# A kernel of two graph layers on eight cores: turned copies placed apart, three loaded tiles, layer two in four pieces

## What was changed

The tiles that are loaded a second time are now those of row groups 4, 5 and 6 (row blocks 6 to 11) by the last chunk, three and not four; group 3's two strips (rows 4 and 5) are transposed on TensorE as the others. The turned copies of rows 8 to 11 by columns 12 to 15 are written to quad (0, 1) and no longer over their source, and buffers that lay there move. The input x for the products comes in three parts and not in two, the last two later. Layer two's second pair of chunks is cut into pieces of 2, 1 and 1 blocks of 128 columns of each chunk, where it was 3 and 1. `y` is copied and transposed in halves, the second into the gate's banks. The last piece is stored from ScalarE's queue. The orders of all engines are new; of the order strings only the ends are shown.

```diff
@@ -125,8 +125,8 @@
             _at += P * _size
-X_PARTS = [(0, 4), (4, NB)]
-X_AFTER = [max(n for n, load in enumerate(LOADS) if load[0][0] == g) for g in range(len(X_PARTS))]
+X_PARTS, X_GROUPS = [(0, 4), (4, 8), (8, NB)], (0, 2, 4)
+X_AFTER = [max(n for n, load in enumerate(LOADS) if load[0][0] == g) for g in X_GROUPS]
 TILE_NEEDS = {t: 16 * len([load for load in LOADS if load[0] == t]) for t in TILES}
@@ -151,8 +151,8 @@
-LOADED_ROWS, LOADED_COLS = (1, 2), NC_ - 1
-LOADED_TILES = [(g, LOADED_COLS) for g in range(NGR) if quad_group(g) in LOADED_ROWS]
+LOADED_GROUPS, LOADED_COLS = (4, 5, 6), NC_ - 1
+LOADED_TILES = [(g, LOADED_COLS) for g in LOADED_GROUPS]
 LOADED_STRIPS = [n for n, (m, c) in enumerate(STRIPS) if (group_of(m), c) in LOADED_TILES]
@@ -193,45 +193,47 @@
 PE_ORDER = """
...
-    strip33 gate33 turn5.6 turn4.7 gate34 gate35 own6 prod8.1 prod8.0 prod9.1 turn5.7 gate36 gate37 strip36
-    strip37 turn5.8 prod10.1 prod11.1 own7 turn6.7 strip38 gate38 turn7.8 prod11.0 strip39 own8 turn6.8 gate39
-    prod9.0 prod13.0 prod10.0 prod12.0 prod15.0 prod14.0 prod13.1 y0 prod14.1 prod12.1 prod15.1 layer0.0
-    layer1.0 y1 layer2.0 layer3.0 layer0.1 layer1.1 layer4.0 layer5.0 layer6.0 layer7.0 layer8.0 layer9.0
-    layer10.0 layer11.0 layer2.1 layer12.0 layer13.0 layer14.0 layer15.0 layer3.1 layer4.1 layer5.1 layer6.1
-    layer7.1 layer8.1 layer9.1 layer10.1 out0 layer11.1 layer12.1 layer13.1 layer14.1 layer15.1 layer0.2
-    layer1.2 layer2.2 out1 layer3.2 layer4.2 layer5.2 layer6.2 layer7.2 layer8.2 layer9.2 layer10.2 layer11.2
-    layer12.2 layer13.2 layer14.2 layer15.2 out2
+    turn4.7 gate32 strip32 prod6.0 strip33 gate33 gate34 turn4.8 turn5.7 gate35 prod8.1 prod8.0 prod9.1 gate36
+    own6 turn5.8 strip36 gate37 strip37 turn6.7 turn6.8 strip38 gate38 prod10.0 prod11.1 own7 gate39 turn7.8
+    strip39 own8 prod10.1 prod11.0 prod9.0 prod13.0 prod12.0 prod14.0 prod15.0 prod12.1 y0 prod15.1 prod14.1
+    prod13.1 layer0.0 layer1.0 y1 layer2.0 layer3.0 layer0.1 layer1.1 layer4.0 layer5.0 layer2.1 layer6.0
+    layer7.0 layer8.0 layer9.0 layer10.0 layer11.0 layer12.0 layer13.0 layer14.0 layer15.0 layer3.1 layer4.1
+    layer5.1 out0 layer6.1 layer7.1 layer8.1 layer9.1 layer10.1 layer11.1 layer12.1 layer13.1 layer14.1
+    layer15.1 layer0.2 layer1.2 layer2.2 layer3.2 out1 layer4.2 layer5.2 layer6.2 layer7.2 layer8.2 layer9.2
+    layer10.2 layer11.2 layer12.2 layer13.2 layer14.2 layer15.2 layer0.3 layer1.3 layer2.3 layer3.3 layer4.3
+    layer5.3 out2 layer6.3 layer7.3 layer8.3 layer9.3 layer10.3 layer11.3 layer12.3 layer13.3 layer14.3
+    layer15.3 out3
 """
...
-    turn6.8 gate39 y0 y1 out0 out1 out2
+    own8 y0 y1 out0 out1 out2 out3 store0
...
-    center7 scale6 scale7 norm0 norm1 last0 norm2 last1 last2
+    scale6 scale7 norm0 norm1 last0 last1 norm2 norm3 last2 last3
...
@@ -281,12 +283,16 @@
+TURNED_APART = (2, 3)
 Z_STEPS = 2
 LN1_BLOCKS = 2
 LN1_PARTS = [(c, q, q + LN1_BLOCKS) for c in range(NC_) for q in range(0, G, LN1_BLOCKS)]
 LN1_STEPS = 3 * LN1_BLOCKS + 1
-PIECES = [(0, 0, G), (1, 0, G - 1), (1, G - 1, G)]
+PIECES = [(0, 0, G), (1, 0, 2), (1, 2, 3), (1, 3, G)]
 def ln2_steps(piece):
@@ -338,8 +344,9 @@
         x1 = z1[:, :, 1:Z1]
-        y2_bank = [acc[:, 0, :], acc[:, 1, :], kt[:, 0, :]]
-        yn2_bank = [wt[:, 0, :], wt[:, 1, :], kt[:, 1, :]]
+        y2_bank = [acc[:, 0, :], acc[:, 1, :], gate[:, 0, :], kt[:, 0, :]]
+        yn2_bank = [wt[:, 0, :], wt[:, 1, :], gate[:, 1, :], kt[:, 1, :]]
+        yn_bank = [wt, gate]
         def quad(i, j):
@@ -357,8 +364,9 @@
                "move": later[:, NB * P // 2:NB * P].bitcast(BF16).rearrange("p (n t r) -> p n t r", t=TERMS, r=R)}
-        x_res = quad(0, 1)[:, 0:NB * C].rearrange("p (n c) -> p n c", c=C)
-        y_sb = quad(0, 1)[:, NB * C:].rearrange("p (k m) -> p k m", k=PAIRS)
+        turned_rows = quad_rows(0, 1)
+        x_res = quad(2, 2)[:, 0:NB * C].rearrange("p (n c) -> p n c", c=C)
+        y_sb = quad(0, 3)[:, NB * C:].rearrange("p (k m) -> p k m", k=PAIRS)
         t1 = quad(0, 2)[:, 0:NB * C].rearrange("p (n c) -> p n c", c=C)
@@ -432,14 +440,16 @@
             q = m % G
-            return quad_rows(c, chunk_of(m))[:, :, q * P:(q + 1) * P]
+            rows = turned_rows if (c, chunk_of(m)) == TURNED_APART else quad_rows(c, chunk_of(m))
+            return rows[:, :, q * P:(q + 1) * P]
         def turned_place(g, q):
             r, end = GROUPS[g][0] % G, (GROUPS[g][1] - 1) % G + 1
             if chunk_of(q) == quad_group(g):
                 return quad_rows(chunk_of(q), chunk_of(q))[:, q % G, r * P:end * P]
-            return quad_rows(quad_group(g), chunk_of(q))[:, r:end, q % G * P:(q % G + 1) * P]
+            rows = turned_rows if (quad_group(g), chunk_of(q)) == TURNED_APART else quad_rows(quad_group(g), chunk_of(q))
+            return rows[:, r:end, q % G * P:(q % G + 1) * P]
         def block_of_k(r, q):
@@ -542,10 +552,12 @@
         def pe_y_turned(pe, pair):
-            pe_wait(pe, y_out, pair + 1)
-            for q in range(G):
-                t = pe.transpose(wt[:, pair, q * P:(q + 1) * P], y_sb[:, pair, q * P:(q + 1) * P], ident[:, :])
-            t.then_inc(yn_ready, 1)
+            pe_wait(pe, k_ready, NS)
+            for half in range(2):
+                pe_wait(pe, y_out, 2 * pair + half + 1)
+                for q in range(2 * half, 2 * half + 2):
+                    t = pe.transpose(yn_bank[half][:, pair, q * P:(q + 1) * P], y_sb[:, pair, q * P:(q + 1) * P], ident[:, :])
+                t.then_inc(yn_ready, 1)
         def pe_layer2(pe, m, n):
@@ -553,8 +565,8 @@
                 pe_wait(pe, ones_placed, 1)
-                pe_wait(pe, y_out, pair + 1)
-                if n == 2:
+                pe_wait(pe, y_out, 2 * pair + 2)
+                if n == 3:
                     pe_wait(pe, kt_kept, COPIES_BEFORE[-1])
@@ -632,12 +644,19 @@
             act.wait_ge(product_done, max(products_of(range(NB), [pair]), products_of(range(NB // 2), range(PAIRS))))
-            act.activation(y_sb[:, pair, :], acc[:, pair, :], ACT.Copy).then_inc(y_out, 1)
+            for half in range(2):
+                at = slice(half * CW // 2, (half + 1) * CW // 2)
+                act.activation(y_sb[:, pair, at], acc[:, pair, at], ACT.Copy).then_inc(y_out, 1)
         def act_y2(act, n):
             pair, q0, q1 = PIECES[n]
             act.wait_ge(piece_done, n + 1)
             act.activation(y2_sb[:, pair, q0 * P:q1 * P], y2_bank[n][:, 0:(q1 - q0) * P], ACT.Copy).then_inc(y2_out, 1)
+        def act_store(act):
+            piece = PIECES[-1]
+            act.wait_ge(x2_ready, len(PIECES))
+            act.dma_start(of_piece(out, piece), of_piece(out_sb, piece)).then_inc(out_stored, 16)
         def act_stack(act, n):
@@ -663,6 +682,8 @@
                     act_y2(act, *what)
+                elif kind == "store":
+                    act_store(act)
                 else:
@@ -733,15 +754,15 @@
             t, means = of_chunk(t1, *part), of_chunk(mean_var, *part)
-            yn = wt[:, pair, :].rearrange("p (q h c) -> p q h c", h=2, c=C)[:, q0:q1, h, :]
+            yn = yn_bank[q0 // LN1_BLOCKS][:, pair, :].rearrange("p (q h c) -> p q h c", h=2, c=C)[:, q0:q1, h, :]
             done = n * LN1_STEPS
-            v.wait_ge(yn_ready, pair + 1)
             if n == 0:
                 v.wait_ge(scale_in, 16)
                 v.wait_ge(z_step, NGR * Z_STEPS)
                 v.tensor_scalar(scaled_d[:, :], d_sb[:, :], scale_sb[:, 0:1], None, ALU.mult).then_inc(scaled_ready, 1)
                 v.wait_ge(scaled_ready, 1)
                 v.wait_ge(xres_in, 16)
+            v.wait_ge(yn_ready, 2 * pair + q0 // LN1_BLOCKS + 1)
             for q in range(LN1_BLOCKS):
@@ -894,9 +915,9 @@
             sp.dma_start(scale_sb[:, :], w_scale.to_broadcast([P, 1])).then_inc(scale_in, 16)
-            sp.wait_ge(product_done, products_of(range(2 * G), [0]))
+            sp.wait_ge(product_done, products_of(range(2 * G, 3 * G), [1]))
             sp.dma_start(x_res, x).then_inc(xres_in, 16)
-            for n, piece in enumerate(PIECES):
+            for n, piece in enumerate(PIECES[:-1]):
                 sp.wait_ge(x2_ready, n + 1)
```

More of the change, by code:

```diff
@@ L195 @@
 PE_ORDER = """
[L196 to L200, removed]
@@ L201 @@
-    gate20 prod2.0 own3 gate21 strip22 turn2.3 gate22 turn2.5 strip23 gate23 turn2.4 strip24 gate24 own4 gate25
-    strip25 prod4.1 prod5.1 gate26 turn3.8 gate27 prod5.0 prod4.0 turn3.7 turn2.6 gate28 strip28 gate29 strip29
-    turn3.6 turn3.5 prod6.1 prod7.1 own5 turn4.5 gate30 gate31 turn4.8 strip32 turn4.6 prod7.0 prod6.0 gate32
-    strip33 gate33 turn5.6 turn4.7 gate34 gate35 own6 prod8.1 prod8.0 prod9.1 turn5.7 gate36 gate37 strip36
-    strip37 turn5.8 prod10.1 prod11.1 own7 turn6.7 strip38 gate38 turn7.8 prod11.0 strip39 own8 turn6.8 gate39
@@ L211 @@
-    layer12.2 layer13.2 layer14.2 layer15.2 out2
```

(42 more changed lines are left out.)

## What the kernel has to compute

```python
# x: (8, 2048, 64), adj: (8, 2048, 2048), U: (2048, 16), all float32
def layer_one(x, W, U, w_scale):
    Ws = 0.5 * (W + swapaxes(W, -1, -2))
    K = Ws * sigmoid(U @ U.T)[None]
    d = rsqrt(maximum(K.sum(-1), 1e-12))
    K = K * d[:, :, None] * d[:, None, :]
    return w_scale * einsum('bnm,bmc->bnc', K, x)

def layer_two(nodes, edges):
    A = edges + eye(N)
    return einsum('bij,bjd->bid', A, nodes) / sum(A, axis=2, keepdims=True)

x = layernorm(x + layer_one(x, adj, U, w_scale))
x = layernorm(x + layer_two(x, adj))
```

## Baseline

| what | value |
|---|---|
| time, median of 3 runs (lowest to highest) | 126.45 us (126.19 to 128.0) |
| time of the profiled execution; its span on the slowest core | 127.51 us; 125.8 us |
| spans of the eight cores | 123.2 to 125.8 us |
| busy over the span: PE, DVE, ACT, POOL | 106.3, 76.3, 56.5, 29.5 us |
| read from memory | 20.05 MB |
| loads of a tile in the other orientation (k_sb<-in_w) | 4 of 512 KB |
| DMA engines' busy share 10 to 30, 30 to 50, 50 to 66, 66 to 72 us | 0.97, 0.98, 0.95, 0.45 |
| PE busy in those four stretches and in 72 to 80 us | 17.19, 17.12, 14.47, 6.00, 8.00 us |
| granted TensorE clock 0 to 10, 10 to 30, 30 to 118 us | 0.88, 0.89, 1.00 of full speed |
| chain of what ended last: PE, SP's queue, DMA, DVE | 39%, 21%, 21%, 10% |

### One profiled run, no edit

How to read it: one execution, slowest core, us unless ns; L and a number is a source line. 1 busy time by engine, 2 the same in 40 slices (tenths; PEclk the granted TensorE clock), 3 DMA queues, 4 the chain that set the end, 5 groups by cost and what they waited for, 6 DMA issues and landing times.

```text
span 125.8 us, 2079 instructions; the slowest of 8 cores (123.2 to 125.8 us)
## 1 busy us (share of the span) xinstructions
PE 106.3 (85%) x648; PEld 55.7 (44%) x648; DVE 76.3 (61%) x281; ACT 56.5 (45%) x217; POOL 29.5 (23%) x61
## 2 busy tenths in 40 slices
PE   5576778898759989999699999998999999999500
PEld 4364544464533637355345655332333334448400
DVE  1840999525986867687459464109998000089992
ACT  4347666778765889559749458111000001001000
POOL 2001031600024006006016426403444000003242
PEclk9975699999999999999999999999999999999965
DMA  3898999999999999999987000000000000000022
GB/s 104 159 323 182 336 359 300 325 319 332 326 307 291 341 322 299 297 338 318 317 274 208 29 0 0 3 0 0 5 0 3 0 0 0 0 5 0 0 83 83
DMA packets 10267, 20.71 MB, mean 165 GB/s; under 512 B 1040, under 2 KB 3856, under 8 KB 10256
## 3 DMA queue, kind: packets, MB, share of 16 engines
q1 hardware_dynamic: 10256, 20.58, 52.0%
HBM read 20.05 MB, written 0.52 MB: 164 GB/s over the span
## 4 chain that ended last, share of the span: by engine, by line
PE 39%; SPq 21%; DMA 21%; DVE 10%; issue 3%; ACT 2%; POOL 1%; POOLq 1%
DMA v_sb<-in_v 21%; SPq L885 18%; PE acc L561 17%; PE acc L516 12%; PE kt L539 4%; PE wt L498 3%; SPq L891 2%; DVE k_sb L792 2%; PE gate L508 1%; POOL rstd L857 1%; ACT gate L603 1%; DVE k_sb L786 1%; DVE k_sb L789 1%; PE wt L547 1%; SPq L894 1%
## 5 line engine op out<-in xcount | busy, mean ns | idle before, releaser
L516 PE MATMUL acc<-k_sb,z_sb 128*64 128x512 f32 x128 | 31.0, 605 | 0.3 <-POOL z_sb L837 0.3
L722 DVE SCALAR_TENSOR_TENSOR k_sb<-k_sb,gate 128x512 f32<-128x512 f32 (+3 forms) x40 | 23.6, 605 | 5.7 <-ACT gate L603 4.9
L714 DVE TENSOR_TENSOR k_sb<-v_sb,wt 128x512 f32<-128x512 f32 (+3 forms) x32 | 18.4, 585 | 14.2 <-PE wt L498 14.1
L629 ACT ACTIVATE k_sb<-kt 128x256 f32<-128x256 f32 (+1 forms) x71 | 23.4, 345 | 7.5 <-PE kt L539 7.2
L561 PE MATMUL acc<-v_sb,u_both 128*64 128x512 f32 (+1 forms) x128 | 24.7, 541 | 0.5 <-DVE u_both L765 0.5
L603 ACT ACTIVATE gate<-gate 128x512 f32<-128x512 f32 (+3 forms) x40 | 20.3, 525 | 9.1 <-PE gate L508 8.9
L498 PE MATMUL wt<-ident,v_sb 128*128 128x128 f32 x104 | 18.2, 295 | 3.5 <-DMA v_sb<-in_v 2.5
L539 PE MATMUL kt<-ident,k_sb 128*128 128x128 f32 x113 | 17.6, 277 | 0.1
L498 PEld LDWEIGHTS wt<-ident,v_sb 128*128 128x128 f32 x104 | 13.1, 150 | 8.5 <-DMA v_sb<-in_v 6.6
L508 PE MATMUL gate<-u_both 128*128 128x512 bf16 (+3 forms) x40 | 13.6, 367 | 3.3 <-DVE k_sb L722 2.6
L539 PEld LDWEIGHTS kt<-ident,k_sb 128*128 128x128 f32 x113 | 13.0, 140 | 6.3 <-issue 2.4
(11 more groups left out here) (63 smaller groups left out, 89.4 us busy)
## 6 DMA issues: line engine op xcount, KB each, us to landing
v_sb<-in_v SPq DMA_DIRECT2D x21, 512.0 KB, 13.4
v_sb<-in_v SPq DMA_DIRECT2D x20, 256.0 KB, 7.6
k_sb<-in_w SPq DMA_DIRECT2D x4, 512.0 KB, 15.0
k_sb<-in_x SPq DMA_DIRECT2D x1, 512.0 KB, 5.3
z_sb<-in_x SPq DMA_DIRECT2D x1, 384.0 KB, 8.1
v_sb<-in_v SPq DMA_DIRECT2D x2, 128.0 KB, 6.6
out_x<-k_sb SPq DMA_DIRECT2D x1, 256.0 KB, 2.0
v_sb<-in_v SPq DMA_DIRECT2D x1, 192.0 KB, 7.0
```

Source lines behind the costliest of these rows:

```text
L516: mm = pe.matmul(acc[C * h:C * (h + 1), pair, :], z_sb[:, place(m), :], k_row(m, 2 * pair + h), start=(m == 0), stop=True, skip_group_chec ...
L629: act.activation(dst, src, ACT.Copy, accum_out=row_parts[:, place(q), turned_slot(g):turned_slot(g) + 1]).then_inc(kt_kept, 1)
L714: v.tensor_tensor(out, rows, other, ALU.add).then_inc(s_ready, 1)
L722: v.scalar_tensor_tensor(out=dst, in0=dst, scalar=0.5, in1=gate[:, s % 2, 0:strip_width(m, c)], op0=ALU.mult, op1=ALU.mult, accum_out=row_ ...
```

## Expected

Loads and TensorE share the limit to about 63 us, TensorE alone to 84 us, VectorE bounds the tail. Gains of 0.4 + 0.3 + 1.85 = 2.55 us take 126.45 to 123.9 us, range 122.0 to 125.7.

## Measured

The edit saved 2.9% of the run time.

The changed kernel took 123.25 us (median of 4 runs, 123.04 to 123.68), the kernel before 126.8 us beside it (4 runs, 126.19 to 128.0). The ratio is 0.9713, with a 95% interval of 0.9632 to 0.9793: 2.9% faster, 3.55 us between the medians. The profiled execution's spans run from 120.6 to 121.6 us, where they ran from 123.2 to 125.8 us before.

The account below looks back on a forecast made before the run.

Parts of the forecast that it names:

- the first term: Up to layer one's end: earlier loaded tiles, less the added transposes, gain 0.4 us; called the loosest term.
- The step that failed: Loads: 512 KB less lands later tiles about 1.7 us sooner, can remove TensorE's 1.22 us wait; eight transposes cost about 1 us.
- frees the order: Ahead of layer one's end: the new place of the turned copies frees the order, but removes no work.
- The layer norm's term: Layer norm one: with y in halves VectorE starts before all four transposes, 0.66 us, have ended; 0.3 us gained.
- The tail's mechanism: Layer two's end: earlier transposes and a 256-column second piece leave VectorE free when the last transpose ends; 1.85 us gained.
- The store from ScalarE's queue: Last piece's store at the kernel's end: storing from another queue gives nearly nothing.
- The strongest way to the other side: Up to 84 us: added transposes and new order lengthen TensorE's stage by 2.5 us, eating the tail's gain, leaving 126.4 us.

## Review

### Why the prediction was right, and where a step of it missed

The forecast was 123.9 us in the range 122.0 to 125.7, and 123.25 us was measured: inside the range, 0.65 us below the middle. It gave faster by over 2% the largest chance, 0.50, and the ratio is 0.9713. Its sum was 0.4 us up to layer one's end, 0.3 us at the first layer norm and 1.85 us in the tail. The profiled executions have 1.0, 0.64 and 1.60 us, of which the first is 0.5 to 0.6 us beside two other kernels that do the same work as the kernel before up to there. So the first term came out near its size by luck: the mechanism given for it brought nothing, and another one, which was put at nothing, brought it.

**The main cause** of the gain is in two parts of like size, both for the most part a matter of order. The first is the tail: with four pieces, the early transposes and the new orders of layer two put into the kernel before, alone, it took 124.7 us where the kernel before took 126.33, 1.6 us less. The second is the order of the work ahead of layer two. The changed kernel with the fourth load put back took 123.29 us, 1.4 us less than the kernel with the tail alone, and what sets the two apart is that order, the new place of the turned copies and y in halves. With the old orders put back into the changed kernel, and all the rest kept, it took 125.94 us, and layer two began 1.8 us later, so without the new order the rest of this part is worth nothing. Those 2.7 us also hold what three loads cost under the old orders.

**The step that failed** is the one on the loads: one load of 512 KB less would let the tiles land 1.7 us sooner and so remove TensorE's wait of 1.22 us for a tile, for a gain of 0.4 us after the price of eight transposes. The tiles do land sooner (the DMA engines' share from 66 to 72 us fell from 0.45 to 0.04 on the slowest cores), and the waits do shrink: with the smaller loads alone put into the kernel before, TensorE waited for a tile between 30 and 66 us on one core of eight, where it had done so on six, and from 10 us on 0.8 us a core where it had been 1.7. But the kernel became slower, 127.32 us beside 126.33 (ratio 1.0092), and putting the fourth load back into the changed kernel left the time at 123.29 us. Two things were wrong in the step. The wait of 1.22 us was read on the slowest core; over the eight cores the waits for tiles between 30 and 66 us add up to between 0 and 2.3 us, 1.0 us at the median. And the price was counted too low: eight transposes at the 0.66 us for four that the prediction quotes are 1.3 us and not about 1 (0.9 us by the chain of waits), and TensorE's waits for the gate bank between 30 and 66 us grew from 1.3 to 1.8 us a core to 2.0 us on each. The larger idle time was elsewhere: 2.68 us from 30 to 50 us (median of the cores), most of it in TensorE's waits for VectorE to free a gate bank (1.8 of 2.34 us on core 1). The DMA engines' share of 0.97 to 0.98 did not make loads the limit: under the new orders with all four loads it is 0.98 to 0.99 from 30 to 50 us, and from 10 to 66 us TensorE waits for a tile on three cores of eight, 1.1 us at most, where the kernel before has 0.7 to 2.5 us on every core. So the new order took most of those waits with it, at the old number of loads.

**What brought the gain ahead of y** was the new orders, of which the prediction said only that the new place "frees the order". In TensorE's order a step that waits holds up ready steps behind it: a third gate matmul in a row waited 1.41 us for VectorE, with transposes ready behind it. In the changed kernel the waits of that stretch are at most 0.33 us. The Trainium skill, "TensorE: Matmul & The Clock Gate", section "Architectural detail: the array is 16× 32×32, not 1× 128×128", says that VectorE and ScalarE are strict first-in-first-out and that TensorE can pull weight loads ahead of running matmuls. The trace agrees: in those 1.41 us none of the transposes behind the gate ran, and VectorE ended its two strips before the multiplication that would have freed the bank.

**The layer norm's term**, 0.3 us for y in halves, was right in size: with y whole the changed kernel took 123.75 us, 0.5 us more (the intervals of the two ratios overlap; the median spans over the cores of all runs, 121.3 and 120.95 us, differ by 0.35), and the trace has 0.4 us. What was not seen is that in the new order VectorE scales the first part before it centers the second. With y whole under the new orders the stretch from y's transposes to layer two shortened by 0.57 us (3.85 to 3.28 us) and the wait of 0.47 us was gone; with y in halves under the old orders it shortened by 0.37 us (to 3.48). The order of VectorE was not changed by itself, so that it is this swap, which took the wait, is read from the traces and not shown by a run.

**The tail's mechanism** was right: VectorE came to the last piece late, and now it waits for it (0.61 us). The size was 1.85 us and the trace has 1.60 us. From layer two's first matmul to the end of its last transpose TensorE now takes 30.95 us where it took 30.58 (116.36 - 85.41 and 118.52 - 87.94). The sum left this out; the smaller pieces and one more stop for transposes are the likely reason, not tested apart. Neither half does it alone as far as was tried: with only the first piece's transposes moved the kernel gained 0.7 us (125.64 beside 126.33), since the second piece of 384 columns then kept VectorE idle for 2.38 us; the smaller pieces without the early transposes were not tried. The store from ScalarE's queue was called worth nearly nothing; it was not tried apart. From the end of VectorE's last multiplication to the end of the span it is 2.2 us before (123.63 to 125.8) and 2.0 us after (119.57 to 121.6).

The strongest way to the other side, a TensorE stage longer by 2.5 us up to 84 us, did not come about. Part of it was real, though: under the old orders the smaller loads, and with them the added transposes, made the kernel 1.0 us slower.

The granted clock is no rival for the gain ahead of y. In the changed kernel the two cores with mean clocks of 0.96 on the first die begin y at 81.00 and 81.15 us, and the two with 0.99 to 1.00 at 81.79 and 81.11; before, the core with 0.953 begins it first of all, at 81.43 us, and the one with 0.989 at 83.09.

Open: the new place of the turned copies was not taken away by itself in the changed kernel, since the new orders rely on it. With the old orders it brought nothing that shows: y's transposes start at 83.1 us with it and at 82.6 us without, both with three loads (medians of the cores). Nor is it settled which engine's order carries what share.

### What to carry to other kernels

When one engine is near full through a stage, sum its idle time there on every core, not on the slowest alone, and look at who ends each wait; a transfer removed can buy no more than the waits for it, and what replaces the transfer is paid in full. In engines that work in order, keep steps that share two banks apart and put ready work between them. Having the freeing engine alternate instead of batching helps too, though in the wait looked at here it was the smaller part, some 0.3 of 1.41 us. At a kernel's end, size the last pieces so that the engine behind is idle when each piece arrives, and check both the start of the first piece and the arrival of the second: mending only the first gave 0.7 of 1.6 us here. And take a split by stage from more than one execution: one of them put 1.0 us where others put 0.5 to 0.6.

### What the runs showed of the hardware that was not expected

In the two kernels with three loads and the old orders, TensorE's granted clock fell a second time, between 34 and 42 us, in 3 of 16 profiled cores, on each of them down to 0.50 of full speed (1.2 GHz) over a stretch of 2 us; in the 48 profiled cores of the other six kernels it stayed at 1.00 between 30 and 50 us. TensorE had been idle for 1.41 or 1.42 us just before, waiting for VectorE, but all 16 cores have that wait, and so has the kernel before. Two of the three cores have no wait there that the 13 others lack: core 3 and core 0 of the kernel with only the loads changed have the same waits ahead of the fall (0.26 and 0.28 us, then 1.41 us), and only core 3 fell. So idle time of this kind can bring the fall on or not, and what decides it stays open. The price can be read from these two cores: the eight product matmuls that come next start at 37.71 us on core 0 and at 38.65 on core 3, 0.94 us later although core 0 waits 0.27 us more there. The Trainium skill, "TensorE: Matmul & The Clock Gate", section "HAM oscillation — how this bites in real kernels", tells of idle gaps between groups of matmuls after which the clock is throttled and the next group starts cold; the three cores that fell agree in kind, the other 13 with the same gap do not. Since the metric is the slowest of eight cores, a fall on one of them can set the time: core 1 of that kernel, which also waited 0.83 us for a tile, began layer two at 88.61 us, 2.2 us after the median one.
